# Feed-forward values turned in squares of 32 by VectorE and by DMA instead of by TensorE

## The chip, the cores and the metric

The kernel runs on one core of a Trainium2 chip. Its engines run side by side, each with its own instruction stream, and wait for one another by semaphores: TensorE (PE, with its weight loads PEld), VectorE (DVE), ScalarE (ACT), GpSimd (POOL) and SyncE (SP), which issues the DMA transfers. The metric is the device time of one execution in microseconds (us), the median over several runs.

## The reference

A block of cross attention, then a feed-forward block whose inputs and weights are rounded to blockwise FP4 values first:

```python
def fp4_quant_dequant(x):          # along the last dim, blocks of 16
    scale = jnp.maximum(jnp.max(jnp.abs(xb), axis=-1, keepdims=True) / 6.0, 1e-12)
    idx = jnp.searchsorted(_MID, jnp.abs(xb / scale))
    return _GRID[idx] * jnp.sign(xb / scale) * scale
...
x = x + cross_attention(layernorm(x), ctx_1024)
gate = fp4_linear(layernorm(x), w_gate)
up = fp4_linear(layernorm(x), w_up)
x = x + fp4_linear(silu(gate) * up, w_down)
```

`x` is 16 x 224 x 512, the hidden width 1408, all in float32.

## The kernel before, in words

The attention stage fills the first two thirds of the time and is not changed. The feed-forward stage (`feed_forward`) works on 28 tiles of 128 rows. For each tile it needs the quantized x (512 columns) and later the quantized hidden values (1408 columns) with the columns on the partitions, since a matmul contracts over partitions. TensorE turns them: `turn_x` (L1212, 4 transposes of 128x128) and `turn_h` (L1246, 11 transposes in three chunks of 512, 512 and 384 columns) write a PSUM bank, ScalarE copies it to a rounded "high" half (L1270, L1291), and VectorE subtracts that from the bank to get the "low" half (L1350 `turn_x_lo`, L1366 `turn_h_lo`). Each product is then three matmuls of high and low halves: `gate_up` (L1233, three chunks of 24 matmuls) and `down` (L1258, 33 matmuls).

In between, ScalarE applies silu to the gate (L1283), VectorE multiplies it with up (`hidden`, L1359), and quantizes in nine passes (`quantize_step`, L1019 to L1034). One such set of nine passes covers 1920 columns: the hidden values of tile n-1 and the normalized x of tile n+2. The norm is bn_stats, bn_aggr (L1316, L1319), two small GpSimd instructions, and `normalize` (L1322). `store` adds the residual (L1371), and SP stores the result.

The order of work is written out by hand: `period_units(n)` lists the units of one period (one tile) in one list, and each engine runs the units that concern it in that order, waiting on semaphores. Work is pipelined over tiles: in period n stand gate/up of tile n, quantization of h of n-1 and x of n+2, the turning of x of n+1 and h of n-2, down of n-2, the store of n-3 and the load and norm of n+3. `phases` runs the first three periods with the turning of the down weights woven in (`with_down`), then a hardware loop of two periods per turn, and the last periods with what is left. Tiles 0 and 1 have their x made ready in the attention stage. The semaphore `h_lo` counts the chunks of h whose low half is made, `x_lo` the tiles of x, `hidden_done` the hidden chunks.

The waits on which the pace rests are these:

```python
elif kind == "gate_up":
    reached(pe, x_lo, tile + 1)
    reached(pe, hidden_done, q - 1)      # q = 3 * tile + chunk
...
elif kind == "load":                     # SP
    reached(sp, x_normed, tile - 1)
    sp.dma_start(xn[n % 2][:, :], ...)
...
elif kind == "norm":                     # VectorE
    dve.wait_ge(x_loaded[n % 2], 16 * (i + n // 2) + 16)
    nc.vector.bn_stats(stats[:, :], xn[n % 2][:, :]).then_inc(ln_steps, 1)
```

Of the kernel before, what the change touches and what calls it, by code (L numbers as in the profile page):

```python
# [12 lines left out]
F32 = mybir.dt.float32  # L13
F32R = mybir.dt.float32r
U32 = mybir.dt.uint32
ALU = mybir.AluOpType
# [1020 lines left out]
def period_units(n, first=None, left=None):  # L1037

    def has(k):
        return (first is None or first + k >= 0) and (left is None or k < left)

    def quant(*steps):
        return [("quant", n, s, has(-1), has(2)) for s in steps if has(-1) or has(2)]

    def when(k, *units):  # L1050
        return list(units) if has(k) else []

    return [*when(3, ("load", n + 3)), *when(0, ("gate_up", n, 0)), *quant(1, 2),
            *when(-3, ("store", n - 3)), *quant(3, 4), *when(-1, ("load_res", n - 1)),
            *when(1, ("turn_x", n + 1)), *when(-2, ("turn_h", n - 2, 0, has(1))),
            *when(3, ("norm", n + 3)), *when(0, ("hidden", n, 0), ("gate_up", n, 1)),
            *quant(5), *when(1, ("turn_x_lo", n + 1)), *quant(6), *when(-2, ("turn_h_lo", n - 2, 0)),
            *when(-2, ("turn_h", n - 2, 1, has(1)), ("down", n - 2, 0), ("turn_h", n - 2, 2, has(1))),
            *quant(7), *when(0, ("hidden", n, 1)), *when(-2, ("turn_h_lo", n - 2, 1)),
            *when(3, ("normalize", n + 3)), *when(0, ("gate_up", n, 2)), *quant(8),  # L1060
            *when(-2, ("turn_h_lo", n - 2, 2)),  *when(0, ("hidden", n, 2)),
            *when(-2, ("down", n - 2, 1), ("down", n - 2, 2)), *quant(9)]
# [23 lines left out]
def feed_forward(nc, ctx, x1, out, ffn, ident, ln_consts, tiles, ffn_quant, xqt, fs):  # L1086

    def sb(name, shape, dt=F32):
        return ctx.enter_context(nc.sbuf_tensor(name, shape, dt))
# [4 lines left out]
    def sem(name):  # L1094
        return ctx.enter_context(nc.semaphore(name))


    W = F + D
    xn = [sb(f"f_xn{i}", [P, D]) for i in range(2)]
# [4 lines left out]
    quantized = sb("f_quantized", [P, W])  # L1104
    hqt = [sb(f"f_hqt{h}", [P, FC, P], F32R) for h in range(2)]
# [30 lines left out]
    h_turned = sem("f_h_turned")  # L1136
    h_hi = sem("f_h_hi")
# [4 lines left out]
    def phases(engine, body):  # L1142

        body(0, ffn_start_units())
        body(0, with_down([u for u in period_units(0, first=0) if u[0] not in ("turn_x", "turn_x_lo")], range(6)))
# [12 lines left out]
    def chunk(c):  # L1158

        return slice(CH[c], CH[c + 1])  # L1160

# [7 lines left out]
    def _(sp):  # L1169
# [4 lines left out]
        def body(i, units):  # L1174
            for kind, n, *_rest in units:
# [26 lines left out]
    def _(pe):  # L1202
        def body(i, units):
            for kind, n, *rest in units:
                tile = 2 * i + n
                if kind == "turn_x":
                    reached(pe, q_steps, quant_count(tile, QSTEPS))
                    reached(pe, x_lo, tile)
                    reached(pe, h_lo, 3 * (tile - 4) + 2)
                    for c in range(KC):  # L1210
                        col = F + c * P
                        last = nc.tensor.transpose(turn_bank[0][:, c * P:(c + 1) * P], quantized[:, col:col + P],  # L1212
                                                   ident[:, :])
                    last.then_inc(x_turned, 1)
                elif kind == "down_turn":
# [21 lines left out]
                elif kind == "turn_h":  # L1237
                    c, after_x = rest
                    q = 3 * tile + c
                    reached(pe, q_steps, quant_count(tile + 3, QSTEPS))  # L1240
                    reached(pe, h_lo, q - 1 if c else q)
                    if c == 1 and after_x:
                        reached(pe, x_lo, tile + 4)
                    for m in range(CH[c] // P, CH[c + 1] // P):
                        col = m * P - CH[c]
                        last = nc.tensor.transpose(turn_bank[1 - c % 2][:, col:col + P],  # L1246
                                                   quantized[:, m * P:(m + 1) * P], ident[:, :])
                    last.then_inc(h_turned, 1)
                elif kind == "down":
# [3 lines left out]
                    if c == 0:  # L1253
                        reached(pe, y_done, tile)
                        pe.wait_ge(down_lo, FC)
# [8 lines left out]
    def _(act):  # L1264
        def body(i, units):
            for kind, n, *rest in units:
                tile = 2 * i + n
                if kind == "turn_x":
                    act.wait_ge(x_turned, tile + 1)
                    nc.scalar.activation(xqt[n % 2][0][:, :, :], by_chunk(turn_bank[0][:, :]),  # L1270
                                         ACT.Copy).then_inc(x_hi, 1)
                elif kind == "down_turn":
# [12 lines left out]
                elif kind == "turn_h":  # L1285
# [3 lines left out]
                    act.wait_ge(h_turned, q + 1)  # L1289
# [20 lines left out]
    def _(dve):  # L1310
        def body(i, units):
            for kind, n, *rest in units:
# [11 lines left out]
                elif kind == "quant":  # L1324
# [9 lines left out]
                    if step == QSTEPS and with_x:  # L1334
                        reached(dve, x_turned, tile + 2)
                    if step == QSTEPS and with_h:
                        reached(dve, h_turned, 3 * (tile - 1))
# [3 lines left out]
                                  [w[:, cols] for w in work], [s[:, blks] for s in scales]).then_inc(q_steps, 1)  # L1341
                elif kind == "down_turn_lo":
# [5 lines left out]
                elif kind == "turn_x_lo":  # L1348
                    dve.wait_ge(x_hi, tile + 1)
                    nc.vector.tensor_tensor(xqt[n % 2][1][:, :, :], by_chunk(turn_bank[0][:, :]),  # L1350
                                            xqt[n % 2][0][:, :, :].bitcast(F32), ALU.subtract).then_inc(x_lo, 1)
# [24 lines left out]
def cross_attention_ffn(nc, dram, out):  # L1376
    batches = dram["x"].shape[0]
    x1 = nc.dram_tensor("x1_scratch", (batches, SQ, D), F32, kind="Internal").ap()
    ffn_raw = [dram[n] for n in ("gate", "up", "down")]
    ffn_quant = [nc.dram_tensor(f"ffn_quant{n}", w.shape, F32, kind="Internal").ap() for n, w in enumerate(ffn_raw)]  # L1380
    with ExitStack() as whole:
# [26 lines left out]
        with ExitStack() as ctx:  # L1408
            feed_forward(nc, ctx, x1, out, [*gate_up, down], ident, ln_consts, batches * SQ // P, ffn_quant, xqt, fs)
# [33 lines left out]
```

## Time and profile before

| what | value |
|---|---|
| median of 3 runs | 2183.93 us (2182.44 to 2186.1) |
| the profiled execution | 2185.45 us, of which the span of the trace 2183.9 |
| feed-forward stage | from 1473.1 us to the end |
| busy over the whole span | PE 2125.7 us (97%), DVE 1624.2 (74%), ACT 868.1 (40%), POOL 96.7 (4%) |
| granted TensorE clock, mean | 0.993 |

The span is the time from the first to the last instruction of the trace; the execution's own time lies 1.55 us above it. Busy shares are means over stages: the feed-forward stage has to be read from its own stretch. Durations of one instruction come from groups by form, and what lies between two instructions from an engine's order of time, where a row gives the start, the length, the instruction with its output and inputs, and in brackets the idle time before it with what ended it. Rows of several merged instructions give their number as xN. A DMA's row on SP is the issue; its landing is told in the view of DMA issues.

### The profile page before, as it was taken

The page shows a single profiled execution, that of the slowest core. Times are in us where ns is not written, and L with a number is a line of the kernel's source. Part 1 is how long each engine was busy: PE and PEld are TensorE (multiplying, and loading weights), DVE is VectorE, ACT ScalarE, POOL GpSimd, SP SyncE. Part 2 cuts the span into 40 slices and gives each one's busy share as a digit, 9 for nine tenths or more (in the row PEclk, how much of TensorE's full clock was granted, in tenths as well). Part 3 has the DMA queues.
Part 4 walks back from the last instruction along what each step waited for, and adds up shares of the span by engine and source line. Part 5 has one row for each costly group of instructions (what it writes and reads, how often), then busy time and mean ns, then how long its engine had stood idle before and what let it go on. Part 6 is the DMA issues. An engine that isn't in the chain of part 4 may idle for free. (4 is left out here: it accounts for less than half of the span.)

```text
span 2183.9 us, 43991 instructions
## 1 busy us (share of the span) xinstructions
PE 2125.7 (97%) x17252; PEld 1838.1 (84%) x17252; DVE 1624.2 (74%) x2818; ACT 868.1 (40%) x1805; POOL 96.7 (4%) x162
## 2 busy tenths in 40 slices
PE   6999999999999999999999999979999999999998
PEld 5888898888888888888888888858888888888886
DVE  5767777777677777777777777758787877878765
ACT  5555455455554554555545545432111111111111
POOL 0000000000000000000000000000000000000000
PEclk9999999999999999999999999989999999999999
DMA  4443444534534445344344453432001000010000
GB/s 159 117 128 91 127 103 124 133 95 118 132 90 122 107 123 135 96 116 133 95 123 106 121 137 97 116 118 87 30 30 42 29 29 29 34 38 29 24 20 29
DMA packets 124444, 197.24 MB, mean 90 GB/s; under 512 B 29824, under 2 KB 72320, under 8 KB 121840
## 3 DMA queue, kind: packets, MB, share of 16 engines
q1 hardware_dynamic: 123552, 193.55, 32.9%
q8 instruction: 118, 1.93, 0.4%
q10 hardware_dynamic: 720, 1.31, 0.2%
q14 instruction: 54, 0.44, 0.1%
HBM read 75.67 MB, written 23.33 MB: 45 GB/s over the span
## 5 line engine op out<-in xcount | busy, mean ns | idle before, releaser
L730 DVE TENSOR_REDUCE row_max<-max_bank 128x1 f32<-128x376 f32 (+1 forms) x896 | 450.4, 537 | 163.1 <-PE max_bank L552 162.6
L631 ACT ACTIVATE probs<-score_bank 125x448 f32<-125x448 f32 x768 | 399.9, 542 | 291.1 <-PE score_bank L566 288.2
L526 PE MATMUL proj_bank<-attention_operands 128*128 128x256 f32 x2304 | 304.7, 282 | 0.0
L566 PE MATMUL score_bank<-qstack,kstack 103*128 103x224 f32 x1536 | 300.3, 282 | 1.4 <-DMA kstack<-k_low 1.3
L504 PE MATMUL proj_bank<-attention_operands 128*128 128x376 f32 (+1 forms) x1536 | 291.1, 338 | 7.4 <-DVE k_low L752 3.8
L526 PEld LDWEIGHTS proj_bank<-attention_operands 128*128 128x128 f32 x2304 | 288.9, 189 | 0.1
L566 PEld LDWEIGHTS score_bank<-qstack,kstack 103*128 103x128 f32 x1536 | 256.3, 191 | 37.0 <-issue 35.1
L504 PEld LDWEIGHTS proj_bank<-attention_operands 128*128 128x128 f32 x1536 | 263.5, 191 | 11.0 <-DVE k_low L752 5.4
L1283 ACT ACTIVATE f_act_gate<-gate_bank 128x512 f32<-128x512 f32 (+1 forms) x84 | 47.3, 563 | 504.4 <-PE up_bank L1233 504.4
L1233 PE MATMUL gate_bank<-gate_up,early 128*128 128x512 f32 (+1 forms) x1008 | 233.7, 381 | 1.5 <-PEq L1404 1.5
L1233 PE MATMUL up_bank<-gate_up,early 128*128 128x512 f32 (+1 forms) x1008 | 228.8, 376 | 0.0
L581 PE MATMUL pv_bank<-probs,values 125*32 125x224 f32 x3072 | 219.5, 358 | 0.0
L587 PE MATMUL pv_bank<-probs,ones 125*32 125x224 f32 x3072 | 216.3, 353 | 0.0
L1258 PE MATMUL down_bank<-ffn_down_hi,f_hqt 128*128 128x512 f32 x616 | 206.0, 401 | 6.5 <-DVE f_hqt L1366 6.5
L1233 PEld LDWEIGHTS up_bank<-gate_up,early 128*128 128x128 f32 x1008 | 184.9, 188 | 30.6
L1233 PEld LDWEIGHTS gate_bank<-gate_up,early 128*128 128x128 f32 x1008 | 181.1, 188 | 29.6 <-issue 2.0
L1359 DVE TENSOR_TENSOR f_hidden<-f_act_gate,up_bank 128x512 f32<-128x512 f32 (+1 forms) x84 | 54.0, 643 | 136.2 <-ACT f_act_gate L1283 136.2
L781 DVE RECIPROCAL heads<-pv_bank 128x112 f32<-128x112 f32 x128 | 108.6, 850 | 49.3 <-PE pv_bank L587 49.3
L1258 PEld LDWEIGHTS down_bank<-ffn_down_hi,f_hqt 128*128 128x128 f32 x616 | 116.9, 190 | 33.6 <-DVE f_hqt L1366 7.3
L552 PE MATMUL max_bank<-early 128*128 128x376 f32 x448 | 132.2, 347 | 7.0 <-DVE row_max L730 6.3
L587 PEld LDWEIGHTS pv_bank<-probs,ones 125*32 125x32 f32 x3072 | 100.1, 110 | 45.9 <-issue 0.7
L581 PEld LDWEIGHTS pv_bank<-probs,values 125*32 125x32 f32 x3072 | 86.9, 109 | 54.3 <-issue 17.6
(134 smaller groups left out, 2773.8 us busy)
## 6 DMA issues: line engine op xcount, KB each, us to landing
kstack<-k_low SPq DMA_DIRECT2D x256, 93.8 KB, 2.3
kstack<-early SPq DMA_DIRECT2D x256, 93.8 KB, 2.2
kstack<-k_high SPq DMA_DIRECT2D x256, 93.8 KB, 2.2
ctx_raw<-in_ctx SPq DMA_DIRECT2D x15, 1500.0 KB, 7.7
qstack<-early SPq DMA_DIRECT2D x384, 28.0 KB, 1.9
qstack<-q_part SPq DMA_DIRECT2D x384, 28.0 KB, 1.8
ffn_quant<-fw_share SPq DMA_DIRECT2D x48, 176.0 KB, 2.1
xn<-in_x SPq DMA_DIRECT2D x16, 448.0 KB, 9.7
```

The costliest lines, as they stand in the source:

```text
L504: last = nc.tensor.matmul(out[:, 0:hi - lo], w_hi_lo[W_K][ws][:, c, g * P:(g + 1) * P], ctx_part[cs][:, c, lo:hi], start=(n == 0), stop=(n ...
L526: last = nc.tensor.matmul(out[:, 0:256], ctx_part[cs][:, c, kt * KW:kt * KW + P], w_hi_lo[W_V][ws][:, c, half * 256:(half + 1) * 256], sta ...
L552: nc.tensor.matmul(out[:, 0:hi - lo], masked_columns[t % 2][:, m * P:(m + 1) * P], k_part[t % 2][0][:, lo:hi], start=True, stop=True).then ...
L566: last = nc.tensor.matmul(score_bank[j % 2][:, k * SQ:(k + 1) * SQ], kstack[t % 2][0:STK, j, kt * KW:kt * KW + P], qstack[t % 2][:, j, :], ...
L581: last = nc.tensor.matmul(pv_bank[j * DK:(j + 1) * DK, 0:SQ], values[:, t % NG // 2, kt, col:col + DK], probs[p][:, j, k, :], start=(kt == ...
L587: last = nc.tensor.matmul(pv_bank[j * DK:(j + 1) * DK, SQ:2 * SQ], ones[0:KW, :], probs[p][:, j, k, :], start=False, stop=(kt == KT - 1), ...
L631: nc.scalar.activation(probs[p][:, j, :, :], score_bank[j % 2][0:KW, 0:2 * SQ].rearrange("p (k q) -> p k q", k=2), ACT.Exp, scale=float(DK ...
L730: nc.vector.tensor_reduce(row_max[:, m, kh:kh + 1], mbank[:, 0:KSPLIT[kh + 1] - KSPLIT[kh]], AX.X, ALU.max).then_inc(max_reduced, 1)
L781: nc.vector.reciprocal(heads[:, half], pv_bank[:, SQ + half.start:SQ + half.stop])\
L1233: last = nc.tensor.matmul(banks[par][:, 0:w], xqt[n % 2][xs_][:, kc, :], ffn[m][ws][:, kc, chunk(c)], start=(k == 0), stop=(k == 11))
L1258: last = nc.tensor.matmul(down_bank[n % 2][:, :], hqt[hs][:, m, :], ffn[2][ws][:, m, :], start=(m == 0 and k == 0), stop=(m == FC - 1 and ...
L1359: nc.vector.tensor_tensor(hidden[:, chunk(c)], act_gate[par][:, 0:w], up_bank[par][:, 0:w], ALU.mult).then_inc(hidden_done, 1)
```

## The change

In the periods before the last one TensorE no longer transposes. After step 9 of the quantization one VectorE instruction (`strips`) transposes the 1920 columns in squares of 32x32 within each group of 32 partitions, into a tile `strips`. SP stores that tile to a DRAM scratch (one transfer) and reads it back in four transfers, one for each group of 32 columns in a chunk of 128, each into 32 partitions of a tile `turned` (`bounce`). What arrives there is the full transpose. The high halves are ScalarE copies from `turned` (`x_hi`, `h_hi`; h in one instruction over 1408 columns), the low halves VectorE subtractions (`x_lo`, `h_lo`). The order within a period is new: steps 1 to 6 stand first, then the norm, step 7, the store, steps 8 and 9 with hidden chunk 0 and the normalization between them, then h_lo, hidden chunk 1, strips, x_lo, hidden chunk 2. TensorE runs the three gate/up chunks, then all of down.

For the last tile the hidden values are quantized in three chunks, each with its own nine steps (`last_quant`), and tiles 26 and 27 are still turned by TensorE (`ffn_last_units`). The hardware loop becomes a Python loop that writes out all its periods.

```diff
@@ period_units, ffn_last_units
+    return [*when(3, ("load", n + 3)), *when(0, ("gate_up", n, 0)), *quant(1, 2, 3, 4, 5, 6), *when(3, ("norm", n + 3)),
+            *quant(7), *when(-3, ("store", n - 3)), *when(-1, ("load_res", n - 1)), *when(-2, ("h_hi", n - 2)),
+            *when(1, ("x_hi", n + 1)), *quant(8), *when(0, ("hidden", n, 0)), *when(3, ("normalize", n + 3)), *quant(9),
+            *when(-2, ("h_lo", n - 2)), *when(0, ("gate_up", n, 1), ("hidden", n, 1), ("gate_up", n, 2)),
+            *([("strips", n, has(-1), has(2))] if spread else []), *when(1, ("x_lo", n + 1)),
+            *when(-2, *[("down", n - 2, c) for c in range(3)]), *when(0, ("hidden", n, 2)),
+            *([("bounce", n, has(-1), has(2))] if spread else [])]
...
+    return [("gate_up", 3, 0), *quant(1, 2, 3, 4, 5, 6, 7, 8), ("h_hi", 1), ("hidden", 3, 0), *quant(9), ("h_lo", 1),
+            ("gate_up", 3, 1), ("store", 0), ("load_res", 2), *last(0, 1, 2, 3, 4), ("hidden", 3, 1), *last(0, 5, 6),
+            ("gate_up", 3, 2), ("turn_h", 2, 0), ("turn_h", 2, 1), ("turn_h_lo", 2, 0), ("turn_h_lo", 2, 1),
+            ("down", 1, 0), ("turn_h", 2, 2), ("hidden", 3, 2), *last(0, 7, 8, 9), ("turn_h_lo", 2, 2),
+            ("down", 1, 1), ("down", 1, 2), ("turn_h", 3, 0), *last(1, 1, 2, 3, 4, 5, 6, 7, 8, 9),
...
+            ("turn_h_lo", 3, 2), ("store", 2), ("down", 3, 1), ("down", 3, 2), ("store", 3)]
@@ feed_forward
+    in_squares = quantized[:, :].rearrange("p (k c j) -> p c k j", c=HG, j=DK)
+    strips = sb("f_strips", [P, HG, WC, DK])
+    turned = sb("f_turned", [P, HG, WC, DK])
...
-        with engine.Fori(1, tiles // 2 - 2) as i:
+        for i in range(1, tiles // 2 - 2):
             body(i, period_units(1) + period_units(2))
-        for n in range(1, 6):
+        for n in range(1, 3):
             body(tiles // 2 - 2, period_units(n, left=4 - n))
-        body(tiles // 2 - 2, [("store", 3)])
+        body(tiles // 2 - 2, ffn_last_units())
@@ SP
+                elif kind == "bounce":
+                    part = chunks_of(*_rest)
+                    there = strips_dram[n % 2]
+                    sp.wait_ge(strips_made, tile + 1)
+                    reached(sp, turned_loaded, 16 * HG * (tile - 1))
+                    sp.dma_start(there.rearrange("p (c k j) -> p c k j", c=HG, j=DK)[:, :, part, :],
+                                 strips[:, :, part, :]).then_inc(strips_stored, 16)
+                    sp.wait_ge(strips_stored, 16 * (tile + 1))
+                    sp.wait_ge(x_lo, tile + 2)
+                    reached(sp, h_lo, 3 * (tile - 1))
+                    for c in range(HG):
+                        sp.dma_start(turned[c * DK:(c + 1) * DK, :, part, :], there.rearrange(
+                            "(g i) (c k j) -> c i g k j", i=DK, c=HG, j=DK)[bass.ds(c, 1), :, :, part, :].rearrange(
+                                "a i g k j -> (a i) g k j")).then_inc(turned_loaded, 16)
@@ TensorE
-                if kind == "turn_x":
...
@@ ScalarE
+                if kind == "x_hi":
+                    act.wait_ge(turned_loaded, 16 * HG * (tile - 1))
+                    reached(act, gated, 3 * (tile - 1))
+                    nc.scalar.activation(in_strips(xqt[n % 2][0]), turned_chunks(FC, WC),
                                          ACT.Copy).then_inc(x_hi, 1)
+                elif kind == "h_hi":
+                    act.wait_ge(turned_loaded, 16 * HG * (tile + 2))
...
+                    nc.scalar.activation(in_strips(hqt[0][:, :, :]), turned_chunks(0, FC), ACT.Copy).then_inc(h_hi, 3)
@@ VectorE
+                elif kind == "strips":
+                    part = chunks_of(*rest)
+                    dve.wait_ge(q_steps, quant_count(tile + 2, QSTEPS))
+                    reached(dve, strips_stored, 16 * tile)
+                    nc.vector.transpose(strips[:, :, part, :], in_squares[:, :, part, :]).then_inc(strips_made, 1)
+                elif kind == "x_lo":
                     dve.wait_ge(x_hi, tile + 1)
+                    nc.vector.tensor_tensor(in_strips(xqt[n % 2][1]), turned_chunks(FC, WC),
+                                            in_strips(xqt[n % 2][0]).bitcast(F32), ALU.subtract).then_inc(x_lo, 1)
+                elif kind == "h_lo":
+                    dve.wait_ge(h_hi, 3 * tile + 3)
+                    nc.vector.tensor_tensor(in_strips(hqt[1][:, :, :]), turned_chunks(0, FC),
+                                            in_strips(hqt[0][:, :, :]).bitcast(F32), ALU.subtract).then_inc(h_lo, 3)
```

### Where instructions stand now

TensorE, one whole period from its first gate/up chunk, the one ahead of the loop (before):

```order
L1233 MATMUL gate_bank<-gate_up,early 128x512 x12
L1233 MATMUL up_bank<-gate_up,early 128x512 x12
L1212 MATMUL turn_bank<-ident,f_quantized 128x128 x4
L1246 MATMUL turn_bank<-ident,f_quantized 128x128 x4
L1233 MATMUL gate_bank<-gate_up,early 128x512 x12
L1233 MATMUL up_bank<-gate_up,early 128x512 x12
L1246 MATMUL turn_bank<-ident,f_quantized 128x128 x4
L1258 MATMUL down_bank<-ffn_down_hi,f_hqt 128x512
```

and the same place in the change:

```order
L1279 MATMUL gate_bank<-gate_up,early 128x512 x12
L1279 MATMUL up_bank<-gate_up,early 128x512 x12
L1279 MATMUL gate_bank<-gate_up,early 128x512 x12
L1279 MATMUL up_bank<-gate_up,early 128x512 x12
L1279 MATMUL gate_bank<-gate_up,early 128x384 x12
L1279 MATMUL up_bank<-gate_up,early 128x384 x12
L1308 MATMUL down_bank<-ffn_down_hi,f_hqt 128x512
```

The transposes are gone, and the first down matmul stands behind all three chunks of gate/up.

VectorE, from the end of one period's quantization into the next (before):

```order
L1034 TENSOR_TENSOR f_quantized<-f_round,f_scale 128x1920
L1019 TENSOR_REDUCE f_amax<-f_hidden 128x120
L1021 TENSOR_SCALAR f_scale<-f_amax 128x120
L1023 RECIPROCAL f_inv_scale<-f_scale 128x120
L1025 SCALAR_TENSOR_TENSOR f_scaled<-f_hidden,f_inv_scale 128x1920
L1316 BN_STATS f_stats<-f_xn 128x6
L1318 MEMSET f_spacer 128x1
L1319 BN_AGGR f_mean_var<-f_stats 128x2
L1359 TENSOR_TENSOR f_hidden<-f_act_gate,up_bank 128x512
```

and in the change, from the square transpose to the norm (`f_turned` is what the DMA brought back, `early` holds the halves of x):

```order
L1419 STREAM_TRANSPOSE f_strips<-f_quantized 128x1920
L1422 TENSOR_TENSOR early<-f_turned,early 128x512
L1435 TENSOR_TENSOR f_hidden<-f_act_gate,up_bank 128x384
L1019 TENSOR_REDUCE f_amax<-f_hidden 128x120
L1021 TENSOR_SCALAR f_scale<-f_amax 128x120
L1023 RECIPROCAL f_inv_scale<-f_scale 128x120
L1025 SCALAR_TENSOR_TENSOR f_scaled<-f_hidden,f_inv_scale 128x1920
L1027 TENSOR_SCALAR f_power<-f_scaled 128x1920
L1029 TENSOR_SCALAR f_power<-f_power 128x1920
L1372 BN_STATS f_stats<-f_xn 128x6
L1374 MEMSET f_spacer 128x1
L1375 BN_AGGR f_mean_var<-f_stats 128x2
```

The norm has moved behind steps 5 and 6, and three instructions stand between step 9 and the next step 1, the square transpose, x_lo and the last hidden chunk; h_lo and hidden chunk 1 stand just ahead of them.

SP, one period of the loop (before):

```order
L1195 DMA out<-f_res 128x512
L1191 ISA
L1191 DMA f_res<-x_scratch 128x512
L1179 ISA
L1179 DMA f_xn<-x_scratch 128x512
```

and in the change (`strips_scratch` is in DRAM):

```order
L1239 DMA strips_scratch<-f_strips 128x1920
L1245 DMA f_turned<-strips_scratch 32x4x480 x4
L1220 DMA f_xn<-x_scratch 128x512
L1250 DMA out<-f_res 128x512
L1232 DMA f_res<-x_scratch 128x512
```

Ahead of each load of xn now stand the store of the strips, a wait for it, and the four loads.

## Rows read from the trace of the kernel before

**Rows 1.** Stretches: length, busy us (instructions) of PE, PEld, DVE, ACT, POOL; clock, DMA share, GB/s.

```profile
33.50:39.50 6.00, 6.00 (x51) 6.00 (x50) 3.38 (x7) 3.11 (x5) 0.00 (x0) 1.00 0.56 131
1809.00:1815.00 6.00, 6.00 (x32) 4.95 (x31) 4.52 (x7) 0.91 (x2) 0.74 (x2) 1.00 0.42 131
1930.00:2030.00 100.00, 100.00 (x487) 84.45 (x486) 79.86 (x86) 14.71 (x28) 2.97 (x8) 1.00 0.09 31
2130.00:2184.00 54.00, 44.87 (x203) 36.47 (x201) 28.54 (x32) 6.32 (x12) 0.00 (x0) 0.94 0.09 30
```

**Rows 2.** Order of time, TensorE, one period: start, length, instruction, idle before.

```profile
1783.50 2.96 PE L1233 MATMUL gate_bank<-gate_up,early 128*128 128x512 f32 x12
...
1789.11 0.60 PE L1212 MATMUL turn_bank<-ident,f_quantized 128*128 128x128 f32 x4
...
1789.90 3.05 PE L1233 MATMUL gate_bank<-gate_up,early 128*128 128x512 f32 x12
...
1808.21 2.96 PE L1233 MATMUL gate_bank<-gate_up,early 128*128 128x512 f32 x12
```

**Rows 3.** Groups by form, VectorE, 1564 to 2059 us: busy us, mean ns.

```profile
L1034 DVE TENSOR_TENSOR f_quantized<-f_round,f_scale 128x1920 f32<-128x1920 f32 x20 | 43.0, 2151 | 0.0
...
L1359 DVE TENSOR_TENSOR f_hidden<-f_act_gate,up_bank 128x512 f32<-128x512 f32 x40 | 27.5, 689 | 31.4 <-ACT f_act_gate L1283 31.4
...
L1027 DVE TENSOR_SCALAR f_power<-f_scaled 128x1920 uint32<-128x1920 uint32 x20 | 23.1, 1153 | 0.0
...
L1322 DVE TENSOR_SCALAR f_hidden<-f_xn,f_mean_var,f_rstd 128x512 f32<-128x512 f32 x20 | 10.8, 538 | 0.0
```

**Rows 4.** Order of time, VectorE, start of the stage.

```profile
1493.39 2.15 DVE L1019 TENSOR_REDUCE f_amax<-f_hidden 128x120 f32<-128x1920 f32 x1
...
1498.84 0.69 DVE L1316 BATCH_NORM_STATS2 f_stats<-f_xn 128x6 f32<-128x512 f32 x1
...
1499.66 0.67 DVE L1359 TENSOR_TENSOR f_hidden<-f_act_gate,up_bank 128x512 f32<-128x512 f32 x1
...
1504.30 2.16 DVE L1031 SCALAR_TENSOR_TENSOR f_round<-f_power,f_scaled 128x1920 f32<-128x1920 f32 x1
1506.37 0.68 DVE L1359 TENSOR_TENSOR f_hidden<-f_act_gate,up_bank 128x512 f32<-128x512 f32 x1
```

**Rows 5.** DMA issues: KB each, median us to landing; the ctx line's landings.

```profile
kstack<-k_low SPq DMA_DIRECT2D x256, 93.8 KB, 2.3
...
ctx_raw<-in_ctx SPq DMA_DIRECT2D x15, 1500.0 KB, 7.7
qstack<-early SPq DMA_DIRECT2D x384, 28.0 KB, 1.9
...
out<-f_res SPq DMA_DIRECT2D x28, 256.0 KB, 2.0
f_xn<-x_scratch SPq DMA_DIRECT2D x26, 256.0 KB, 2.8
...
DMA to landing us min/median/max: 6.4/7.7/8.8
```

**Rows 6.** Order of time, SP: the attention stage, then one period of this stage.

```profile
308.95 2.41 SPq L980 DMA_DIRECT2D kstack<-k_low  x4
...
1809.74 0.35 SPq L1195 DMA_DIRECT2D out<-f_res  x1
1811.94 0.33 SPq L1191 DMA_DIRECT2D f_res<-x_scratch  x1
```

**Rows 7.** Order of time, TensorE: first gate/up of tiles 2 and 3.

```profile
1509.10 3.03 PE L1233 MATMUL gate_bank<-gate_up,early 128*128 128x512 f32 x12
...
1536.46 2.96 PE L1233 MATMUL gate_bank<-gate_up,early 128*128 128x512 f32 x12
```

**Rows 8.** Order of time, the last tile: TensorE's gate/up, a VectorE pass.

```profile
2129.39 2.96 PE L1233 MATMUL gate_bank<-gate_up,early 128*128 128x512 f32 x12
...
2155.21 1.62 DVE L1025 SCALAR_TENSOR_TENSOR f_scaled<-f_hidden,f_inv_scale 128x1408 f32<-128x1408 f32 x1
```

More of the change, by code:

```diff
@@ L1051, in when @@
         return list(units) if has(k) else []
[L1053 to L1062, printed above, removed]
+    spread = [("strips", n, has(-1), has(2))] if has(-1) or has(2) else []
@@ L1136, in feed_forward @@
     h_turned = sem("f_h_turned")
+    last_steps = [sem(f"f_last_quant_steps{c}") for c in range(3)]
+    strips_made = sem("f_strips_made")
+    strips_stored = sem("f_strips_stored")
+    turned_loaded = sem("f_turned_loaded")
     h_hi = sem("f_h_hi")
@@ L1205, in body @@
                 tile = 2 * i + n
-                if kind == "turn_x":
[L1207 to L1215, printed above, removed]
+                if kind == "down_turn":
                     pe.wait_ge(down_loaded[n % RAWS], 16 * (n // RAWS) + 16)
@@ L1237, in body @@
                 elif kind == "turn_h":
-                    c, after_x = rest
+                    c = rest[0]
                     q = 3 * tile + c
[L1240 to L1243, printed above, removed]
+                    cols = chunk(c)
+                    if tile == tiles - 1:
+                        cols = last_columns(c)
+                        pe.wait_ge(last_steps[c], QSTEPS)
+                    else:
+                        pe.wait_ge(q_steps, quant_count(tile + 3, QSTEPS))
+                    pe.wait_ge(h_lo, q - 1 if c else q)
                     for m in range(CH[c] // P, CH[c + 1] // P):
                         col = m * P - CH[c]
+                        at = cols.start + col
                         last = nc.tensor.transpose(turn_bank[1 - c % 2][:, col:col + P],
-                                                   quantized[:, m * P:(m + 1) * P], ident[:, :])
+                                                   quantized[:, at:at + P], ident[:, :])
                     last.then_inc(h_turned, 1)
@@ L1333, in body @@
                             reached(dve, hidden_done, 3 * tile)
[L1334 to L1337, printed above, removed]
+                    if step == QSTEPS:
+                        reached(dve, strips_made, tile)
                     cols = slice(0 if with_h else F, W if with_x else F)
@@ L1341, in body @@
                                   [w[:, cols] for w in work], [s[:, blks] for s in scales]).then_inc(q_steps, 1)
+                elif kind == "last_quant":
+                    c, step = rest
+                    if step > 1:
+                        dve.wait_ge(last_steps[c], step - 1)
+                    else:
+                        dve.wait_ge(hidden_done, 3 * tile + c + 1)
+                        dve.wait_ge(q_steps, quant_count(tile + 2, QSTEPS))
+                    if step == QSTEPS and c > 0:
+                        dve.wait_ge(h_turned, 3)
+                    cols = last_columns(c)
+                    blks = slice(cols.start // BLK, cols.stop // BLK)
+                    quantize_step(nc, step, hidden[:, chunk(c)], scaled[:, cols], quantized[:, cols],
+                                  [w[:, cols] for w in work], [s[:, blks] for s in scales]).then_inc(last_steps[c], 1)
                 elif kind == "down_turn_lo":
@@ L1379, in cross_attention_ffn @@
     ffn_raw = [dram[n] for n in ("gate", "up", "down")]
+    strips_dram = [nc.dram_tensor(f"strips{i}_scratch", (P, F + D), F32, kind="Internal").ap() for i in range(2)]
     ffn_quant = [nc.dram_tensor(f"ffn_quant{n}", w.shape, F32, kind="Internal").ap() for n, w in enumerate(ffn_raw)]
@@ L1408, in cross_attention_ffn @@
         with ExitStack() as ctx:
[L1409 removed]
+            feed_forward(nc, ctx, x1, out, [*gate_up, down], ident, ln_consts, batches * SQ // P, ffn_quant, strips_dram, xqt, fs)
 def kernel(x, ctx_1024, L0_xattn_Wq, L0_xattn_bq, L0_xattn_Wk, L0_xattn_bk, L0_xattn_Wv, L0_xattn_bv,
```

35 lines of the change are left out of this document (25 added, 10 removed).

## The prediction

> **What bounds the kernel now.** I read first the table of stretches: the change touches only the feed-forward stage, which starts at 1473 us of the span of 2183.9. In its steady part TensorE is busy for 100.00 us of 100 at a granted clock of 1.00 (2.4 GHz), VectorE for 79.86 and the DMA engines for a tenth; only the last 54 us show TensorE idle, 44.87 busy, clock 0.94 [rows 1]. So TensorE alone sets the pace there. Next I read TensorE's order of time over one period (one tile of 128 rows): it repeats every 1808.21 - 1783.50 = 24.71 us, and the first eight transposes take 1789.90 - 1789.11 = 0.79 [rows 2]. Then VectorE's groups by form: 2.15 us for one pass over 1920 columns, 1.15 for the two one-input passes [rows 3], and its order of time where steps stand back to back: an instruction that waits for nothing starts 0.08 to 0.09 before the end of the one ahead (2.16 long, the next one 2.07 later) [rows 4]. Last the DMA issues with their landing times [rows 5] and SP's order of time [rows 6], since the change puts a trip through DRAM into every period.
>
> **TensorE.** The change takes 15 transposes out of a period (4 for x, 11 for the hidden values). At 0.79/8 each they are 1.48 us, so TensorE alone would need 24.71 - 1.48 = 23.2. That is all that can be won per period, and only if VectorE and the DMA keep within 23.2.
>
> **VectorE.** From the norm's first instruction (bn_stats, which waits for the load of xn) to the end of the square transposes ("strips"), in the new order: norm 0.82 [rows 4], step 7 2.07, store 0.61, step 8 2.07, hidden 0 0.61, normalize 0.46, step 9 2.07, h_lo over 1408 columns 1.54 (a 1408 pass is 1.62 long [rows 8]), hidden 1 0.61, strips 2.15: together 13.0. No row shows the square transpose. The nearest rows are passes over the same 1920 columns, 1.15 and 2.15 [rows 3]; I take 2.15, since the input is read in pieces of 32 and it is the commoner of the two; below it lies 1.15 and above it, if each value costs two steps, 4.3. From the end of strips to the next norm: x_lo 0.61, hidden 2 0.48, steps 1 to 4 5.45 [rows 4], steps 5 and 6 with the waits between them 2.4: 8.9. So VectorE's own work is 13.0 + 8.9 = 21.9, just inside 23.2. The cover is thin, so what matters is whether its waits are longer than 1.3.
>
> **The new wait.** SP works in order: its store of strips (960 KB), four loads of 240 KB into 32 partitions each, and only behind them the load of xn that the next norm needs. Before, SP issued it next after the residual's load, with nothing large ahead of it. Now, from the end of strips to xn landed:
> - SP picks up a landed event after 0.2 (1809.74 plus 2.0 landing, next issue 1811.94) [rows 5, 6]; it does so twice: 0.4.
> - Store: 256 KB out land in 2.0 [rows 5]; 704 KB more (721 kB) at the rate of the long loads of ctx: 1500 KB in at best 6.4, against 2.8 for 256 KB [rows 5], so 1274 kB in 3.6, 354 GB/s: 2.0. Together 4.0. At 131/0.42 = 312 GB/s, the rate per full busy share of today's 256 KB transfers [rows 1], it would be 4.3.
> - Loads: the nearest rows are the k stacks, also 32 partitions: 93.8 KB land in 2.3 [rows 5]. The other 866 KB (887 kB) follow at 131/0.56 = 234 GB/s, the rate per busy share of a stretch with k stacks alone [rows 1]: 3.8. So 6.1. Issuing four takes 2.4 (four took 2.41 [rows 6]) and doesn't bind.
> - xn behind them in the same queue: 262 kB at 312 GB/s, 0.8.
> Sum 0.4 + 4.0 + 6.1 + 0.8 = 11.3, and with the wake-up of VectorE 11.36. VectorE reaches the norm after 8.9, so it waits 2.5 in each period. The loop strips, store, loads, xn, norm, strips is then the bound: 13.0 + 11.36 = 24.36, **24.4** a period against 24.71, TensorE idling some 1.2 of it, mostly before the third gate/up chunk, which waits for hidden 0. Ends: with the loads at the undisturbed 312 GB/s and the square transpose at 1.15 the loop is 22.4 and TensorE's 23.2 holds; with the loads at 168 GB/s (from 28 KB in 1.9 to 93.8 KB in 2.3 [rows 5]: 67 kB in 0.4) they take 7.6 and the loop 25.9.
>
> The Trainium skill speaks against the change here: "SBUF — State Buffer", section "Door 1: The DMA port swizzle", says that a transfer to 32 partitions reaches 8 of the 16 ports and was measured at 189 GB/s, against 328 for 128 partitions. The trace agrees in direction: 234 GB/s per busy share with 32 partitions, 312 with 128 [rows 1]. By the page's 189 the loads would end 0.9 later and a period would be 25.3, slower than before; by the row it is 24.4.
>
> **What else moves, at nothing.** ScalarE's two copies from SBUF (x_hi, and h_hi over 1408 columns) wait for the four loads, which land 0.8 before xn; h_lo, which needs h_hi, comes 8.7 after the norm on VectorE, so several us hide them; without that cover h_lo, and behind it the down matmuls, would be late. SP's out store and residual load stand between xn's load and the next strips: the store is released 3.5 after the norm and SP issues the residual's load 2.2 after it [rows 6], long before strips end at 13.0. The unrolled loop makes the instruction stream longer; the attention stage already streams its code, and TensorE shows no idle time for it there. If that cover went it would show as waits for nothing at each refill.
>
> **Head, last periods, tail.** Tile 2's x halves are now made at the end of period 1. VectorE's step 1 starts at 1493.39 [rows 4]; steps, two hidden chunks, four down_turn_lo, strips and x_lo add up to 21.8, so gate/up of tile 2 starts at 1515.2 instead of 1509.10. From there to tile 3: 0.5 + 0.6 + 7.8, a wait of 1.9, norm to hidden 0 5.7, third chunk 4.2, down 7.7, 28.4: 1543.6 instead of 1536.46 [rows 7], **7.2 lost**. Tiles 3 to 25 are 22 periods: 22 x (24.36 - 24.71) = **-7.7**. The two periods after that load no xn, so TensorE's 23.2 holds: **-3.0**. Tail: 2129.39 [rows 8] to 2183.9 is 54.5; TensorE's own work there, 15.4 + 23.1 + 1.9, with the 3.4 from its last matmul to the end would be 43.8. Quantizing chunk by chunk lets VectorE start before the last gate/up, but its 27 short steps still follow each other; I take half of the idle time away at most, **-4.0** (ends 0 and -10). Sum: -7.5. The profiled execution took 2185.45, so it would take 2178.0; it lies 1.5 above the median 2183.93, so the forecast for the median is **2176.4**. A difference under 0.2%, 4.4 us, can't be told from no change here.
>
> **The rivals.**
> 1. TensorE stays the bound. If the trip takes 10.2 or less, TensorE's 23.2 holds, and up to 11.1 a period is under 24.1. For it: the ctx loads' 354 GB/s, and that the four loads read DRAM, where the k stacks read 32 partitions too. Against it: no row with 32 partitions is faster than 234. At 23.2: head 5.2, -33, -3, -4: 2149.
> 2. Even: the loop comes to 24.5 to 24.9, a third of a us more than I sum, for instance by the store at 312 GB/s. Within 4.4 of 2183.9.
> 3. **Slower by half-rate loads.** Four transfers to 32 partitions each, one after the other, run at 168 to 200 GB/s instead of 234; this is the mechanism of the page above. Break-even is a trip of 11.7; at 168 the period is 25.9, 22 x 1.5 = 33 more than the forecast, 2209. For it: 28 and 93.8 KB differ by 0.4. Against it: the busy share.
> 4. Slower by the square transpose. If it costs twice a plain pass, the loop grows by 2.15 to 26.5: 22 x 2.15 = 47 more, 2223. No row speaks for it except that nothing like it is shown. It decides from 0.3 over 2.15.
>
> **How the numbers follow.** Forecast case (period 24.1 to 24.5) 0.30, rival 1 0.22, rival 2 0.18, rival 3 0.20, rival 4 0.10. Faster by over 0.2%: 0.30 + 0.22 = 0.52; same 0.18; slower 0.20 + 0.10 = 0.30. The range leaves out rival 4 and takes in rival 1's floor and nearly all of rival 3: 2148 to 2206; the forecast case alone is 2170 to 2180.
>
> **What would show it.** Right: bn_stats waits 2 to 3 us for xn in each period, by far VectorE's largest wait; the four loads land about 6 after their first issue; TensorE idles about 1.2 a period before the third gate/up chunk; square transposes at 2.15; gate/up of tile 3 some 7 late. Wrong: TensorE still without a gap (rival 1), loads that land after 7 or more (rival 3), square transposes over 2.5 (rival 4), or idle time of TensorE that waits for nothing.

## The result, and the profile after

| | before | after |
|---|---|---|
| median | 2183.18 us (4 runs, 2182.19 to 2186.1) | 2174.08 us (4 runs, 2172.39 to 2174.35) |
| span of the profiled execution | 2183.9 us | 2172.5 us |

The ratio is 0.9956, with a 95% interval of 0.9944 to 0.9969: faster by 0.44%. The forecast was 2176.4, in a range of 2148 to 2206.

Stretches of the kernel after, the steady part and then the last tile's, from its first gate/up chunk to the end (columns as in [rows 1]):

```profile
1930.00:2030.00 100.00, 96.59 (x436) 79.94 (x435) 90.18 (x83) 13.90 (x20) 10.24 (x8) 1.00 0.41 117
2122.01:2172.50 50.49, 41.71 (x194) 33.48 (x192) 27.16 (x44) 6.33 (x10) 0.00 (x0) 1.00 0.09 32
```

In the steady part TensorE now has gaps, 96.59 busy of 100 where [rows 1] have 100.00, and VectorE has almost none, 90.18 instead of 79.86. The DMA share has gone from 0.09 to 0.41.

TensorE's order of time: the first gate/up chunk of tiles 3, 25 and 27.

```profile
1545.03 2.96 PE L1279 MATMUL gate_bank<-gate_up,early 128*128 128x512 f32 x12
...
2075.87 2.96 PE L1279 MATMUL gate_bank<-gate_up,early 128*128 128x512 f32 x12
...
2122.01 2.96 PE L1279 MATMUL gate_bank<-gate_up,early 128*128 128x512 f32 x12
```

From tile 3 to tile 25 are 22 periods: (2075.87 - 1545.03)/22 = 24.13 us each, against 24.71 in [rows 2]. The next two take (2122.01 - 2075.87)/2 = 23.07 each; they have no norm to wait for.

The profiled execution now divides so: the stage starts 0.8 later (1473.93 instead of 1473.1), the head costs 7.8 (tile 3 at 1545.03 instead of 1536.46, less that 0.8), 22 periods give back 22 x 0.58 = 12.7, the last two 3.2, the last tile 54.5 - 50.5 = 4.0. Together -11.3, and the spans differ by 11.4. The medians differ by 9.1 only, since the profiled execution of before lies 2.3 above its median now and that of after 0.3.

VectorE's order of time through the loop that the prediction named, from one square transpose to the next:

```profile
1827.56 2.17 DVE L1419 STREAM_TRANSPOSE f_strips<-f_quantized 128x1920 f32<-128x1920 f32 x1
...
1840.66 0.69 DVE L1372 BATCH_NORM_STATS2 f_stats<-f_xn 128x6 f32<-128x512 f32 x1 [1.86 <-DMA f_xn<-x_scratch]
...
1851.46 2.17 DVE L1419 STREAM_TRANSPOSE f_strips<-f_quantized 128x1920 f32<-128x1920 f32 x1
```

and SP's, beside it:

```profile
1829.76 0.32 SPq L1239 DMA_DIRECT2D strips_scratch<-f_strips  x1
1833.47 1.74 SPq L1245 DMA_DIRECT2D f_turned<-strips_scratch  x4
1835.26 0.43 SPq L1220 DMA_DIRECT2D f_xn<-x_scratch  x1
```

Strips end at 1827.56 + 2.17 = 1829.73. The store is issued 0.03 later, the loads 3.71 after that, and the norm starts 7.19 behind the loads' issue, 10.93 after strips ended. From there to the next strips' end are 12.97, VectorE's own. The waits of the whole stage (us in total, times, longest):

```profile
DVE f_stats L1372 <- DMA f_xn<-x_scratch: 52.5, 24, 3.6
...
PE gate_bank L1279 <- DVE f_hidden L1435: 22.0, 19, 4.8
```

The norm waits for xn in each of 24 periods, 52.5/24 = 2.2 us, and TensorE's third chunk waits in turn for VectorE, which has been held up by that.

### The profile page after: what moved, and what is told of

Its sections match the earlier page's. It is cut to its first block and busy times, and to the rows that moved or that the text cites. A ratio compares the mean times of both kernels' runs of the same rounds, so it can differ in the third digit from the quotient of the medians.

```text
span 2172.5 us, 42294 instructions
## 1 busy us (share of the span) xinstructions
PE 2090.3 (96%) x16862; PEld 1799.9 (83%) x16862; DVE 1681.3 (77%) x2811; ACT 863.0 (40%) x1753; POOL 144.1 (7%) x162
## 3 DMA queue, kind: packets, MB, share of 16 engines
q10 hardware_dynamic: 720, 1.31, 0.2%
## 5 line engine op out<-in xcount | busy, mean ns | idle before, releaser
L1279 PEld LDWEIGHTS gate_bank<-gate_up,early 128*128 128x128 f32 x1008 | 186.2, 191 | 63.5 <-issue 32.3
L1308 PE MATMUL down_bank<-ffn_down_hi,f_hqt 128*128 128x512 f32 x616 | 197.8, 394 | 0.0
L552 PE MATMUL max_bank<-k_high,q_masked 128*128 128x376 f32 x448 | 130.9, 344 | 0.0
```

What stands on the lines that cost most here:

```text
L552: nc.tensor.matmul(out[:, 0:hi - lo], masked_columns[t % 2][:, m * P:(m + 1) * P], k_part[t % 2][0][:, lo:hi], start=True, stop=True).then ...
L1279: last = nc.tensor.matmul(banks[par][:, 0:w], xqt[n % 2][xs_][:, kc, :], ffn[m][ws][:, kc, chunk(c)], start=(k == 0), stop=(k == 11))
L1308: last = nc.tensor.matmul(down_bank[n % 2][:, :], hqt[hs][:, m, :], ffn[2][ws][:, m, :], start=(m == 0 and k == 0), stop=(m == FC - 1 and ...
```

## The experiments

The theory was that the pace is set by the loop strips, store, four loads, xn, norm, strips, and that this loop closes only because the load of xn stands behind the trip in SP's queue; with xn out of it, TensorE alone would be the bound. The rivals: that VectorE's sum is the bound by itself, and that the trip holds the pace in another way (through h_hi and x_hi, or through contention).

**load_ahead.** The load of xn for tile n+4 is issued a period earlier, ahead of the trip. Its buffer is free by then, since normalize of n+2 was done in the period before.

```diff
-    return [*when(3, ("load", n + 3)), *when(0, ("gate_up", n, 0)), ...
+    return [*when(0, ("gate_up", n, 0)), ...
-            ... *when(0, ("hidden", n, 2)),
+            ... *when(0, ("hidden", n, 2)), *when(4, ("load", n + 4)),
             *([("bounce", n, has(-1), has(2))] if spread else [])]
@@ ffn_start_units
-    return [("load", 2)] + ...
+    return [("load", 2), ("load", 3)] + ...
...
```

> SP issues the load of xn for tile n+4 ahead of the strips' store of period n, instead of behind the four loads. Theory (the loop strips, store, loads, xn, norm bounds a period): bn_stats no longer waits, VectorE's own 21.9 us lie under TensorE's 23.07, so tiles 3 to 25 start 23.1 apart instead of 24.13; 22 x 1.03 = 23 less, and 2 more in the head: about 2149. Rival (the norm's wait only covers another one, of h_hi for the turned values or of hidden 0 for gate/up): the wait moves to h_lo or hidden, the period stays between 23.8 and 24.2, time 2166 to 2175.

Measured: 2152.83 us (4 runs, 2151.7 to 2153.45) against 2183.08 of the kernel before, run beside it, ratio 0.9865 (0.9848 to 0.9881). The stretch of the steady part, VectorE's largest wait from 1530 to 2060 us, and xn's landing there:

```profile
1930.00:2030.00 100.00, 100.00 (x455) 83.75 (x454) 94.06 (x86) 14.40 (x21) 10.25 (x8) 1.00 0.44 129
```

```profile
DVE f_hidden L1437 <- ACT f_act_gate L1341: 20.1, 43, 0.7
```

```profile
f_xn<-x_scratch SPq DMA_DIRECT2D x21, 256.0 KB, 2.9
```

TensorE is without a gap again, the wait of the norm is gone (one of 3.9 is left, in the head), and the period is (2052.99 - 1545.38)/22 = 23.07, the same as in the last two periods of the kernel after. VectorE's sum is inside it: its largest wait, 20.1/43 = 0.5 us each time, is now for ScalarE's gate behind TensorE. The theory holds, and this kernel beats both others.

**norm_late.** The same loop is opened from the other end: the load stays where it is and the norm is moved behind step 7, 2 us later.

```diff
-            *quant(1, 2, 3, 4, 5, 6), *when(3, ("norm", n + 3)), *quant(7),
+            *quant(1, 2, 3, 4, 5, 6, 7), *when(3, ("norm", n + 3)),
```

> Only VectorE's order is changed: the norm stands behind step 7 instead of ahead of it; SP's queue stays as in the change. Theory (loop strips, trip, xn, norm, strips): norm to strips is 2.07 shorter, 10.9 + 11.1 = 22.0, which is under TensorE's 23.07, so the period comes to 23.1 with the load as late as before, and the time to about 2152. Rival (what counts is when xn lands, and all behind it shifts with it; or GpSimd's two instructions, now ahead of step 8, make the normalization wait): VectorE waits about as long somewhere else, the period stays above 23.7, 2165 or more.

Measured: 2153.29 us (4 runs, 2152.24 to 2154.99) against 2184.57, ratio 0.9856 (0.984 to 0.9871). The period is 23.07 and one wait for xn is left, 3.7 in the head; VectorE's largest wait is again the one for ScalarE's gate, 15.3 us in 22 times. One pass, 2.04 from its start to the next instruction's (1841.49 to 1843.53 in the period shown above), has gone from the loop's side behind the norm to the side that runs beside the trip. So the loop, 24.13 before, is some 2 us shorter and lies under TensorE's 23.07.

**twice.** The strips are stored a second time, into a spare scratch, ahead of the real store; nothing reads the copy. This lengthens the trip by 983 kB of DMA and by nothing else.

```diff
+                    sp.dma_start(strips_dram[2 + n % 2]...[:, :, part, :],
+                                 strips[:, :, part, :]).then_inc(spare_stored, 16)
                     sp.dma_start(there...[:, :, part, :], strips[:, :, part, :]).then_inc(strips_stored, 16)
```

> SP stores the strips twice, first into a DRAM scratch that nobody reads, then as in the change: 960 KB more in the queue per period. Theory (loop): the loads and xn come later by the whole of it, 2.3 us (at the 424 GB/s by which 960 KB land 1.7 later than 256 KB) to 3.1 (at 312 GB/s), a period is 26.4 to 27.2, the time 2225 to 2243. Rival (the trip has slack and VectorE's or TensorE's own work sets the pace): under 1 us per period, below 2196.

Measured: 2232.2 us, one run. VectorE's wait for xn from 1530 to 2060 us (us in total, times, longest):

```profile
DVE f_stats L1376 <- DMA f_xn<-x_scratch: 91.0, 19, 6.2
```

The norm's wait is 91.0/19 = 4.8 instead of 2.2, the period (2133.41 - 1545.39)/22 = 26.73, 2.6 more than 24.13. What the second store adds to the wait goes straight into the period.

**ahead_twice.** Both edits at once. If the trip holds the pace in any other way than through xn, the extra store must still cost 2.6.

> Both edits: xn loaded ahead of the strips, and the strips stored twice. Theory (only xn behind the trip is on the loop; the trip itself has slack until h_lo): turned values land some 12.5 us after strips, h_hi is done by 14, h_lo is due at 17.6, so the period stays 23.1 and the time within 5 of load_ahead alone, about 2149. Rival (the trip itself is the bound): 2 to 3 us more per period than load_ahead, 2195 to 2217.

Measured: 2157.99 us, one run; the period is 23.07, as without the extra store. The time is 6.3 above that of load_ahead's profiled execution (2151.7), and that lies ahead of the stage: the first gate/up chunk comes at 1480.47 instead of 1474.22. So with xn ahead the trip has at least 2.6 us to spare, and h_hi and x_hi, which wait for its end, hold up nothing.

**loads_128.** The four loads bring the same bytes in the same pieces of 1920 bytes, but each into 128 partitions instead of 32. What arrives is not the transpose, so the products are others; the work on every engine is the same.

```diff
-                        sp.dma_start(turned[c * DK:(c + 1) * DK, :, part, :], there.rearrange(
-                            "(g i) (c k j) -> c i g k j", i=DK, c=HG, j=DK)...
+                        sp.dma_start(turned[:, c, part, :], there.rearrange(
+                            "p (c k j) -> p c k j", c=HG, j=DK)[:, c, part, :])
```

> The four loads move the same bytes in rows of the same 1920 bytes, but each into 128 partitions instead of 32 (what arrives in turned is then not the transpose: the feed-forward products are of other values, the work is the same). If 32 partitions slow a transfer, as the k stacks' 234 GB/s against 312 lets one think: the four loads land about 1 us earlier, a period comes down to about 23.2 and the time to about 2152. If they don't (the issue on SP, the rows' size or DRAM sets the rate): landing within 0.3 us, period 24.1, time 2171 to 2177.

Measured: 2149.5 us, one run; period 23.07, median landing of the loads 3.2 after issue and of xn 4.2, where the kernel after has 4.4 and 5.4. First the kernel after, then loads_128:

```profile
f_turned<-strips_scratch SPq DMA_DIRECT2D x100, 240.0 KB, 4.4
f_xn<-x_scratch SPq DMA_DIRECT2D x26, 256.0 KB, 5.4
```

```profile
f_turned<-strips_scratch SPq DMA_DIRECT2D x100, 240.0 KB, 3.2
f_xn<-x_scratch SPq DMA_DIRECT2D x26, 256.0 KB, 4.2
```

The rate of the DMA in 40 slices of 0.6 us, beginning 3.73 ahead of the end of strips; first the kernel after, from 1826:

```profile
DMA  0000000499950089999999920000000190068200
GB/s 0 0 0 0 0 0 0 205 410 410 410 205 0 0 189 336 230 179 205 256 197 211 222 79 0 0 0 0 0 0 0 61 365 10 0 92 256 89 0 0
```

and loads_128, from 1808.35:

```profile
DMA  0000000499950079988951000001009003710000
GB/s 0 0 0 0 0 0 0 205 410 410 410 205 0 0 237 365 327 272 264 328 229 55 0 0 0 0 0 27 0 38 386 14 0 116 280 41 0 0 0 0
```

The store lies in five slices in both, the three full ones at 410 GB/s. The four loads with xn behind them, 1245 kB, take ten slices with 32 partitions and eight with 128. Behind the first two and ahead of the tail they move at 179 to 256 GB/s with 32, at 264 to 328 with 128. That is the 1.2 us by which xn lands earlier, and it is just enough to open the loop: the norm starts 9.77 after strips ended (1812.08 to 1821.85), and with VectorE's 12.97 that makes 22.74, under 23.07. The norm still waits 7 times, at most 0.4. The Trainium skill, "SBUF — State Buffer", section "Door 1: The DMA port swizzle", has 189 and 328 GB/s for the two, measured on single transfers of 1 MiB; worked out from these, an estimate, 983 kB would differ by 5.2 - 3.0 = 2.2 us. The runs agree in direction and show 1.2. By the page's figure the period would have been 25.3, as the prediction worked out; it is 24.13. What the loads took by themselves, and which other terms of the sum moved, stands in the next section.

**old_tail.** The kernel after, with the old order for the last tiles: all periods as `period_units` writes them, the trip through DRAM to the end, the last tile quantized in one piece.

```diff
-        for n in range(1, 3):
+        for n in range(1, 6):
             body(tiles // 2 - 2, period_units(n, left=4 - n))
-        body(tiles // 2 - 2, ffn_last_units())
+        body(tiles // 2 - 2, [("store", 3)])
```

> The change without its separate order for the last tile: the last tiles go through the same periods as all others, hidden values quantized in one piece, turned by VectorE and DMA. My term for the new order of the last tile was 4 against the kernel before. Theory: behind the last gate/up stand nine steps, strips, trip, halves and down one after the other, some 32 us, so the last stretch is 1 to 4 longer than the change's 50.5, and 1 to 3 more where TensorE's clock drops in the wait: 2176 to 2181. Rival (the order for the last tile brings nothing): within 1 of the change, 2173 to 2175.

Measured: 2180.63 us (8 runs, 2177.66 to 2186.76) against 2184.57, ratio 0.9986 (0.9972 to 1.0). The stretch from the last tile's gate/up, and TensorE's two long waits in it:

```profile
2122.98:2179.20 56.22, 42.10 (x172) 33.66 (x170) 27.50 (x24) 5.71 (x6) 0.00 (x0) 0.91 0.27 80
```

```profile
2152.83 0.80 PE L1308 MATMUL down_bank<-ffn_down_hi,f_hqt 128*128 128x512 f32 x1 [6.62 <-DVE f_hqt L1426]
...
2166.54 0.79 PE L1308 MATMUL down_bank<-ffn_down_hi,f_hqt 128*128 128x512 f32 x1 [4.26 <-DVE f_hqt L1426]
```

56.2 instead of 50.5: the new order is worth 5.7 against this one and 4.0 against the kernel before, whose tail did not make the trip. After each of the two waits the down matmuls run at half clock (granted 0.50 from 2152.9 to 2154.7), 0.80 and 0.79 for the first one of 512 columns (0.39 at full clock); in the new order the longest idle time ahead of a matmul in this stretch is 2.44, and its granted clock is 1.00.

**unrolled.** The kernel before, with its hardware loop written out as in the change, and nothing else.

```diff
-        with engine.Fori(1, tiles // 2 - 2) as i:
+        for i in range(1, tiles // 2 - 2):
```

> The kernel before with the hardware loop written out as in the change, nothing else. I costed that at nothing. Theory: within 0.2% of before, period 24.71. Rival (refills of the longer stream, or cheaper waits without registers, move the time): a period off by over 0.1, or more than 4 us in all.

Measured: 2188.15 us (12 runs, 2182.39 to 2194.57) against 2184.57, ratio 1.0008 (0.9995 to 1.0021): no difference. TensorE is busy for 100.00 of 100 and a period is 2113.68 - 2088.98 = 24.70. That holds for the kernel before, in which no transfer is on the path that sets the pace.

**ahead_head.** load_ahead, and in the first periods of the stage hidden chunk 0 stands behind step 4 instead of step 8, and x_lo of tile 2 ahead of step 9, to win back part of the head.

```diff
+    head, now, lo = first in (1, 2), when(0, ("hidden", n, 0)), when(1, ("x_lo", n + 1))
-    return [*when(0, ("gate_up", n, 0)), *quant(1, 2, 3, 4, 5, 6), ...
+    return [*when(0, ("gate_up", n, 0)), *quant(1, 2, 3, 4), *(now if head else []), *quant(5, 6), ...
-            *quant(8), *when(0, ("hidden", n, 0)), ...
+            *quant(8), *([] if head else now), *(lo if first == 1 else []), ...
```

> load_ahead with two moves in the first periods alone: in periods 1 and 2 hidden chunk 0 (and with it the low halves of the down weights) stands behind step 4 instead of step 8, and in period 1 x_lo of tile 2 stands behind hidden chunk 0's old place instead of behind strips. It tests the term for the head, 7.2. Theory (tile 2's gate/up waits for x_lo at the end of period 1 and for a third chunk that the late low halves hold up): gate/up of tile 2 starts about 1509 to 1511 instead of 1517, and tile 3, which then waits for h_lo of tile 0 on VectorE, 2 to 3 earlier than load_ahead's 1545.4: 2149 to 2151. Rival (the head is bound by VectorE's sum alone): tile 3 within 0.5, 2153.

Measured: 2151.15 us (5 runs, 2147.46 to 2154.71), ratio 0.9845 (0.9829 to 0.9861), which can't be told from load_ahead. TensorE's order of time in the head, the rows with idle time and the first chunks of tiles 2 and 3:

```profile
1512.36 0.63 PE L1268 MATMUL down_bank<-ident,f_hqt 128*128 128x128 f32 x4 [3.63 <-DVE ffn_down_lo L1414]
1512.74 4.58 PE L1282 MATMUL gate_bank<-gate_up,early 128*128 128x512 f32 x12
...
1534.14 0.79 PE L1311 MATMUL down_bank<-ffn_down_hi,f_hqt 128*128 128x512 f32 x1 [4.25 <-DVE f_hqt L1429]
...
1543.28 2.95 PE L1282 MATMUL gate_bank<-gate_up,early 128*128 128x512 f32 x12
```

Tile 2 starts earlier, as meant, but tile 3 comes 70.26 after the stage's first chunk, where load_ahead has 71.16 (1545.38 - 1474.22): 0.9 won, where 2 to 3 were expected and the rival had nothing (1543.28 is 2.1 ahead of 1545.38, but 1.2 of that is the earlier start of the stage). The wait before the third chunk has become one before the first down matmul, which needs h_lo of tile 0, from the same VectorE. So the theory that the order of two instructions makes the head's loss fell; the two waits that are left point to VectorE's sum of work there, which no run took away.

## Why the prediction came out

The mechanism was right: the loop through xn replaced TensorE as the bound, and most of what TensorE lost in work came back as a wait. Several sizes were off, in part against each other, so that the sum came so close is partly luck; and one term that was put at nothing was not nothing.

- **VectorE's own part, 13.0.** Measured 12.97 in the period shown, and 12.96 or 12.97 in the other 21. The square transpose takes 2.17 (2.15 taken), so rival 4 falls.
- **The trip, 11.36.** The 22 trips whose strips end from 1538.30 to 2046.63 take 11.22 in the mean, from there to the norm. Store and handoffs were put at 4.0 + 0.4 and took 3.7: the handoff from strips to SP is 0.03, and the bytes above 256 KB move at 410 GB/s, not at the 354 taken from the ctx loads. The loads were put at 6.1 and took 6.6. The fourth load's row in the period shown, issued at 1834.79, 1.32 behind the first:

```profile
f_turned<-strips_scratch SPq DMA_DIRECT2D x1, 240.0 KB, 5.3
```

In the prediction's own form that is 887/(6.6 - 2.3) = 206 GB/s instead of 234, an estimate. It isn't the xn behind them: in load_ahead, where none follows, the fourth load still lands 6.5 after the first one's issue (issued at 1819.04, 1.31 behind the first, landed 5.2 later). xn was put at 0.8 and lands 0.6 behind the loads. So loads, xn and wake-up, 6.95 together, took 7.19. The mechanism of rival 3 was there in part, near the upper end of its 168 to 200 GB/s; its period of 25 and more didn't come about, since store and handoffs took 0.7 less than the sum had.
- **The period, 24.36.** It was 24.13, and the 22 periods gave 12.7 instead of 7.7. This is the largest miss of the sum. Undisturbed trips take 10.88 (below), which would make 12.97 + 10.88 = 23.85, half a microsecond under the forecast; disturbed ones bring some 0.3 of it back. Rival 2, 24.5 to 24.9, falls.
- **TensorE's own, 23.2.** 23.07, seen where nothing holds it. It idles 24.13 - 23.07 = 1.06 a period (1.2 foretold), before the third gate/up chunk, as foretold.
- **The norm's wait, 2.5.** 2.2 on average, up to 3.6.
- **The head, 7.2 lost.** 7.8. Tile 2's gate/up starts at 1515.39 (1515.2 foretold, with the stage 0.8 earlier). Its third chunk comes 16.30 later (16.5 by the prediction's terms), behind a wait of 4.83. The miss is what follows: the third chunk, gate and up, was put at 4.2 and takes 5.64 until the first down matmul at 1537.33, since TensorE's clock fell in the wait (last section); the sum had no term for that.
- **Last two periods and tail, -3.0 and -4.0.** -3.2 and -4.0. For the tail this was a choice between 0 and -10 rather than a sum, so that it hit is luck; old_tail shows the kind (the waits for h_lo) and that the price depends on what it is set against.
- **At nothing:** h_hi and x_hi behind the trip stand (ahead_twice). The unrolled loop was looked for on TensorE alone; there it costs nothing (unrolled), but in the change's loop the trace speaks against it, as follows.

The unrolled code is loaded by DMA while the kernel runs. The larger of the two queues that the profile marks as instruction, from 1565 to 2055 us, packets, MB and share, first in the kernel before with its hardware loop, then in the kernel after:

```profile
q8 instruction: 1, 0.02, 0.0%
```

```profile
q8 instruction: 17, 0.28, 0.2%
```

The other one has 1 packet and 8. Of the 22 trips eleven take 10.75 to 10.98, 10.88 in the mean, and eleven take 11.04 to 12.44, 11.57 in the mean. In each of the longer ones a packet of these queues, 8 or 16 KB, is under way during the store or the loads; among the shorter ones only one has such a packet, and it begins 0.9 us before the norm. The longest trip, from its first load's issue at 1808.06 to 1816.8, where loads and xn land 4.9 and 6.9 after their issue instead of 4.4 and 5.4:

```profile
q8 instruction: 1, 0.02, 1.0%
...
f_turned<-strips_scratch SPq DMA_DIRECT2D x4, 240.0 KB, 4.9
f_xn<-x_scratch SPq DMA_DIRECT2D x1, 256.0 KB, 6.9
```

By that, an estimate, code loads cost 11 x 0.69 = 7.6 us in these 22 periods. The run unrolled has about as many of them (19 and 7) and loses nothing, as no transfer sets its pace. This is read from what falls together; no run took the code loads out of the change, and it isn't shown why a packet of 16 KB costs a trip up to 1.6 us.

Rival 1 didn't come about, though it was only a microsecond away: load_ahead, norm_late and loads_128 shorten or open the loop in three ways, by 1.2 us at the least, and all land on TensorE's 23.07, with 2149.5 to 2153.3 where the rival said 2149.

## What to carry to other kernels

When a change puts a long transfer into a queue that works in order, look at what small transfer stands behind it and who needs that next: here one load of 256 KB, needed by the norm, cost 21 us of the 30 that were to be had (2174.1 and 2183.1 against load_ahead's 2152.8), and an edit of the order brought them back. To size a loop of engine work and DMA, add VectorE's own sum and the trip end to end and compare with the other engine's work; the answer hung on 1 us in 24, so a range that reaches to both sides of it is the honest one. Where the pace is set by such a loop, test it from both ends, by taking a link out (load_ahead, norm_late) and by making one longer (twice): the wait for xn answered to both. And once a trip through DRAM sets the pace, other transfers count as well, code loads among them: a run that shows a side effect to be free in the kernel before (unrolled) does not show it free in the kernel after.

## What the runs showed of the hardware

GpSimd's first norm instruction (one value per partition) took ten times as long in the kernel after. Groups by form, GpSimd: busy us, mean ns, idle before. In the kernel before (L1302) the mean of its 26 was 192 ns; here it is in the kernel after, and then in norm_late:

```profile
L1358 POOL TENSOR_TENSOR f_rstd<-f_mean_var,ln_consts 128x1 f32<-128x1 f32 x26 | 49.0, 1884 | 535.0 <-DVE f_mean_var L1375 535.0
```

```profile
L1358 POOL TENSOR_TENSOR f_rstd<-f_mean_var,ln_consts 128x1 f32<-128x1 f32 x26 | 8.9, 343 | 554.1 <-DVE f_mean_var L1375 554.1
```

In the period shown above it runs from 1841.65 to 1843.66, and VectorE's step 7, which reads two tiles from SBUF, from 1841.49 to 1843.62:

```profile
1841.65 2.01 POOL L1358 TENSOR_TENSOR f_rstd<-f_mean_var,ln_consts 128x1 f32<-128x1 f32 x1 [21.26 <-DVE f_mean_var L1375]
```

In norm_late the store's addition, which reads a PSUM bank, stands behind the norm in place of step 7, and in a steady period GpSimd's instruction takes 0.19. The Trainium skill, "SBUF — State Buffer", section "SBUF: two separate sides", says that VectorE instructions with two SBUF inputs and GpSimd instructions that read SBUF share a port pair as an exclusive lock, held for the whole instruction by whichever starts first; these rows agree, with a hold of 2.0 us. It cost nothing here, as normalize comes 6 us behind the norm (1840.66 and 1846.80).

The other is the granted clock after a pause. TensorE's third chunk behind the idle 4.83 of the head in the kernel after, and the stretch from its start:

```profile
1531.69 3.72 PE L1279 MATMUL gate_bank<-gate_up,early 128*128 128x384 f32 x12 [4.83 <-DVE f_hidden L1435]
```

```profile
1531.70:1533.00 1.30, 1.30 (x4) 1.30 (x5) 1.30 (x2) 0.00 (x0) 0.00 (x0) 0.50 0.00 0
```

It runs at 0.50 at first, the 1.2 GHz level, as do the down matmuls after 6.62 and 4.26 in old_tail. In the steady part, with gaps of about 1 us a period, the clock stays at 1.00, so those gaps cost their own length only.
